# An LSTM with a mixture of experts: the f and g gates in one scale, and the two partial sums added by a reduction

### What is the reference?

```python
x = x + lstm(x, cond, Wx, Wh, b)      # x: (2, 1024, 256), hidden size 256
x = x + mixture(x, cond, ...)         # 2 shared experts, 8 routed ones, top 2

def step(carry, xw_t):                # 1024 steps, one after the other
    prev_h, prev_c = carry
    a = xw_t + prev_h @ Wh            # xw_t = x_t @ Wx + b
    i, f, o = sigmoid(a[:, :H]), sigmoid(a[:, H:2*H]), sigmoid(a[:, 2*H:3*H])
    g = tanh(a[:, 3*H:])
    next_c = f * prev_c + i * g
    next_h = o * tanh(next_c)
    return (next_h, next_c), next_h
```

### What does the change do?

The high weights stay as they are. A third fp16 copy of the hidden state is made in each step: ScalarE multiplies h_hi by 4096 (`h_hi_lo`) once h_hi is written, at the end of its part of the LSTM step and ahead of its part of the mixture. The `high` products take h_lo and this copy as their two columns, so both columns of f and g are in one scale. VectorE adds them with `tensor_reduce` over pairs, in place of the scan; the result is 4 numbers and no longer 8. The seeds of g, f and i, o get different factors (`seed_unit`), tanh of f and g has its own factor (`to_tanh_lo`). TensorE waits for one more semaphore ahead of `high`. On VectorE the operation that makes c_now moves from ahead of h_lo to behind it. The order of TensorE's products is the same.

```diff
@@ -115,7 +115,7 @@
         i_sum, o_sum = (parts[q].rearrange("p (c j) -> p c j", j=PARTS)[:, :, PARTS - 1] for q in (I, O))
         gf_seed = gates.rearrange("p (q n) -> p q n", n=BANK)[:, 0:O, 0:HC * PARTS]
 
-        g_sum, f_sum = (beside(q, HC * PARTS) for q in (G, F))
+        g_sum, f_sum = (beside(q, HC) for q in (G, F))
         tf = beside(F, HC, BESIDE + 32)
         fac, cs = (beside(I, HC * 3, BESIDE + 32 * j).rearrange("p (c j) -> p c j", j=3) for j in (0, 1))
         tc = beside(I, HC, BESIDE + 64)
@@ -164,20 +164,20 @@
         scale = sb("scale", [P, 4, 3])
         tops, s_wh, s_wx, s_xin = scale[:, 0, :], scale[:, 3, 0:1], scale[:, 3, 1:2], scale[:, 3, 2:3]
 
-        sc = sb("sc", [P, 7])
-        unit, two_unit, to_tanh, half_lo, s_wh_lo, wh_g, wh_g_lo = (sc[:, j:j + 1] for j in range(7))
+        sc = sb("sc", [P, 8])
+        unit, two_unit, to_tanh, half_h, s_wh_lo, wh_g, wh_g_lo, to_tanh_lo = (sc[:, j:j + 1] for j in range(8))
+        seed_unit = sb("seed_unit", [P, GATES])
         xw_scale = sb("xw_scale", [P, 2])
 
         largest = sb("largest", [P, MAX_OF])
         first_banks = (*(gates[:, q * BANK:(q + 1) * BANK] for q in (G, F)), up_sh, up_rt, xw_next, gates[:, O * BANK:(O + 1) * BANK])
         wh_times_lo = xw[:, TS * GATES:TS * GATES + KC * H4].rearrange("p (k n) -> p k n", k=KC)
-        hw0 = sb("hw0", [P, GATES])
-        hh = sb("hh", [P, KC, 2, B], F16)
-        h_lo, h_hi = hh[:, :, 0, :], hh[:, :, 1, :]
+        hw0, hw_zero = sb("hw0", [P, GATES]), sb("hw_zero", [P, GATES])
+        hh = sb("hh", [P, KC, 3, B], F16)
+        h_lo, h_hi_lo, h_hi = (hh[:, :, j, :] for j in range(3))
         h32 = sb("h32", [P, 2, HS, HC])
         seeds = sb("seeds", [P, 2, HS, GATES, PARTS])
 
-        part_fac = sb("part_fac", [P, HC, PARTS])
         addend = sb("addend", [P, HC, 3])
         c_now = sb("c_now", [P, HC])
         to = sb("to", [P, HC])
@@ -220,7 +220,7 @@
         s_lw0, s_eye, s_warm = sem("first_half_of_wh_loaded"), sem("eye_loaded"), sem("zeros_ready")
         s_row, s_one, s_top = sem("maxima_in_one_row"), sem("largest_of_all"), sem("largest_on_all_partitions")
         s_xwp0, s_xwc0 = sem("first_xw_product"), sem("first_xw_copied")
-        s_hhi, s_hlo = sem("h_hi_ready"), sem("h_lo_ready")
+        s_hhi, s_hlo, s_hhl = sem("h_hi_ready"), sem("h_lo_ready"), sem("h_hi_times_lo_ready")
 
         s_mul, s_mulio, s_sum, s_tanh = sem("f_g_multiplied"), sem("i_o_multiplied"), sem("f_g_c_summed"), sem("f_o_c_tanh")
         s_scan, s_seeded = sem("scan_operands_ready"), sem("i_seeds_in_place")
@@ -297,8 +297,9 @@
 
             def stage(q, first):
 
-                g.tensor_tensor(seeds[:, q % 2, :, :, 1].rearrange("p s g -> p (s g)"), xw[:, first],
-                                unit.broadcast_to([P, HS * GATES]), ALU.mult).then_inc(s_staged, 1)
+                g.tensor_tensor(seeds[:, q % 2, :, :, 1], xw[:, first].rearrange("p (s g) -> p s g", g=GATES),
+                                seed_unit[:].rearrange("p (o g) -> p o g", o=1).broadcast_to([P, HS, GATES]),
+                                ALU.mult).then_inc(s_staged, 1)
 
             def piece(q, tile):
 
@@ -310,7 +311,7 @@
                 pool.wait_ge(s_piece, 2 * q + 2)
                 g.tensor_tensor(h_part[:, q % 2].rearrange("p k (s b) -> p k s b", b=B),
                                 h32[:, q % 2, :, :].rearrange("p s (k b) -> p k s b", b=B),
-                                half_lo.rearrange("p (k s b) -> p k s b", k=1, s=1).broadcast_to([P, KC, HS, B]),
+                                half_h.rearrange("p (k s b) -> p k s b", k=1, s=1).broadcast_to([P, KC, HS, B]),
                                 ALU.mult).then_inc(s_added, 1)
                 pool.wait_ge(s_added, 2 * q + 1)
                 g.tensor_tensor(x_new[:, :, q * HS * B:(q + 1) * HS * B], h_part[:, q % 2],
@@ -323,7 +324,7 @@
                 take_back(pool, s_piece, 2 * PIECES)
                 take_back(pool, s_added, 2 * PIECES)
 
-            pool.wait_ge(s_scale, 5)
+            pool.wait_ge(s_scale, 8)
             stage(0, slice(GATES, (HS + 1) * GATES))
             for q in range(PIECES):
                 piece(q, 0)
@@ -357,22 +358,20 @@
                     act.wait_ge(s_hi, 4)
                 activation(dst, src, ACT.Identity, scale=by).then_inc(s_hi, 1)
 
-            act.wait_ge(s_scale, 6)
+            act.wait_ge(s_scale, 8)
             by_unit = nc.scalar.alloc_register("by_unit")
             nc.scalar.reg_load(by_unit, to_tanh[0:1, :].bitcast(U32))
-
-            def last_of(sums):
-
-                return sums.rearrange("p (c j) -> p c j", j=PARTS)[:, :, PARTS - 1]
-
-            def lstm(s):
+            by_unit_lo = nc.scalar.alloc_register("by_unit_lo")
+            nc.scalar.reg_load(by_unit_lo, to_tanh_lo[0:1, :].bitcast(U32))
+
+            def lstm(s, n, final=False):
 
                 act.wait_ge(s_sum, 3 * s + F_OF)
-                activation(tf, last_of(f_sum), ACT.Tanh, scale=by_unit).then_inc(s_tanh, 1)
+                activation(tf, f_sum, ACT.Tanh, scale=by_unit_lo).then_inc(s_tanh, 1)
 
                 act.wait_ge(s_sum, 3 * s + G_OF)
-                activation(addend[:, :, 0:2], last_of(g_sum).rearrange("p (c o) -> p c o", o=1).broadcast_to([P, HC, 2]),
-                           ACT.Tanh, scale=by_unit).then_inc(s_scan, 1)
+                activation(addend[:, :, 0:2], g_sum.rearrange("p (c o) -> p c o", o=1).broadcast_to([P, HC, 2]),
+                           ACT.Tanh, scale=by_unit_lo).then_inc(s_scan, 1)
 
                 act.wait_ge(s_mulio, 2 * s + I_OF)
                 activation(fac[:, :, 1], i_sum, ACT.Tanh, scale=by_unit).then_inc(s_scan, 1)
@@ -382,6 +381,10 @@
 
                 act.wait_ge(s_sum, 3 * s + C_OF)
                 activation(tc, cs[:, :, 2], ACT.Tanh, scale=0.5).then_inc(s_tanh, 1)
+
+                if not final:
+                    act.wait_ge(s_hhi, n + 2)
+                    activation(h_hi_lo, h_hi, ACT.Identity, scale=LO).then_inc(s_hhl, 1)
 
             def first_tile(s):
 
@@ -422,7 +425,7 @@
                 activation(x_part[0][:], x_sb[:, :, (tile + 2) * TT:(tile + 3) * TT], ACT.Identity, scale=s_xin).then_inc(s_parts, 1)
 
             for s in range(TS):
-                lstm(s)
+                lstm(s, s)
                 first_tile(s)
                 if s == SPLIT_HI[0]:
                     split_hi(0)
@@ -432,7 +435,7 @@
             for it in range(1, NT):
                 xw_at = xw[:, (it + 1) * (TS * GATES):(it + 2) * (TS * GATES)].rearrange("p (t g) -> p t g", g=GATES)
                 for s in range(TS):
-                    lstm(s)
+                    lstm(s, it * TS + s, it == NT - 1 and s == TS - 1)
                     mixture(s, xw_at)
                     if s == SPLIT_HI[1] and it < NT - 1:
                         split_hi(it)
@@ -485,11 +488,10 @@
             v.memset(x_part[1][:], 0.0).then_inc(s_warm, 1)
             link(v.memset(wx_part[1][:, 0, 0:BESIDE], 0.0))
             link(v.memset(seeds[:], 0.0))
-            link(v.memset(part_fac[:, :, 0], 0.0))
-            link(v.memset(part_fac[:, :, 1], 1.0 / LO))
             link(v.memset(ones[:], 1.0))
+            link(v.memset(hw_zero[:], 0.0))
             link(v.memset(c_now[:], 0.0))
-            link(v.memset(half_lo, 0.5 / LO))
+            link(v.memset(half_h, 0.5 / LO))
             link(v.memset(hh[:], 0.0))
             dve.wait_ge(s_lw0, 16)
             v.tensor_reduce(wmax[:, 0:1], wh_sb[:, 0, :], AX.X, ALU.max, apply_absolute_value=True).then_inc(s_setup, 1)
@@ -512,7 +514,12 @@
             for dst, by in ((wh_g, 2.0), (wh_g_lo, 2.0 * LO), (s_wh, 1.0), (s_wh_lo, LO), (unit, 2.0)):
                 v.tensor_scalar(dst, scale[:, 2, 0:1], 2.0 ** 13 * by, None, ALU.mult).then_inc(s_scale, 1)
             link(v.tensor_scalar(two_unit, scale[:, 2, 0:1], 2.0 ** 15, None, ALU.mult))
-            v.reciprocal(to_tanh, two_unit).then_inc(s_scale, 1)
+            v.tensor_scalar(seed_unit[:, 0:O * HC], scale[:, 2, 0:1].broadcast_to([P, O * HC]), LO * 2.0 ** 14, None,
+                            ALU.mult).then_inc(s_scale, 1)
+            v.tensor_scalar(seed_unit[:, O * HC:GATES], scale[:, 2, 0:1].broadcast_to([P, GATES - O * HC]), 2.0 ** 14, None,
+                            ALU.mult).then_inc(s_scale, 1)
+            link(v.reciprocal(to_tanh, two_unit))
+            v.tensor_scalar(to_tanh_lo, to_tanh, 1.0 / LO, None, ALU.mult).then_inc(s_scale, 1)
             dve.wait_ge(s_xwp0, 1)
             done[0] += 1
             v.tensor_copy(hw0[:, HC:GATES], acc_lg[:, HC:GATES]).then_inc(s_link, 1)
@@ -545,10 +552,12 @@
             dve.wait_ge(s_xwc0, MC)
             v.tensor_tensor(xw[:, 0:GATES], xw[:, 0:GATES], hw0[:], ALU.add).then_inc(s_xwc0, 1)
 
+            first_seed = gates.rearrange("p (q n) -> p q n", n=BANK)[:, :, 0:HC * PARTS].rearrange("p q (c j) -> p q c j", j=PARTS)
             dve.wait_ge(s_xwc0, MC + 1)
```

(24 more changed lines are left out.)

### What did one profiled run look like?

The page is one execution under the profiler, slowest core; times in us unless marked ns, Lnnn a source line. Parts: engine busy times, 40 slices in busy tenths (PEclk is TensorE's granted clock), DMA queues, the critical chain, the costliest instruction groups (busy, mean ns, idle before and its releaser), DMA issues.

```text
span 1881.0 us, 111282 instructions
## 1 busy us (share of the span) xinstructions
PE 1807.7 (96%) x45655; PEld 1605.0 (85%) x45655; DVE 1543.4 (82%) x13319; ACT 855.9 (46%) x5545; POOL 121.8 (6%) x404
## 2 busy tenths in 40 slices
PE   9999999999999999999999999999999999999999
PEld 8888888888888888888888888888888888888888
DVE  7888888888888888888888888888888888888885
ACT  4564444444444444444444444444444444444442
POOL 0000000000000000000000000000000000000000
PEclk9999999999999999999999999999999999999999
DMA  3300000000000000000000000000000000000000
GB/s 134 97 26 4 4 7 4 7 4 4 6 4 7 4 4 7 4 6 4 7 4 4 7 4 7 4 4 7 4 7 4 4 7 4 7 4 7 4 4 7
DMA packets 8448, 20.85 MB, mean 11 GB/s; under 512 B 1280, under 2 KB 5760, under 8 KB 7552
## 3 DMA queue, kind: packets, MB, share of 16 engines
q1 hardware_dynamic: 7504, 13.60, 2.2%
q10 hardware_dynamic: 432, 0.13, 0.0%
HBM read 11.63 MB, written 2.10 MB: 7 GB/s over the span
## 4 chain that ended last, share of the span: by engine, by line
DVE 44%; PE 41%; ACT 10%; issue 5%; DVEq 0%; PEldq 0%
PE gates L860 16%; DVE gates L676 8%; DVE gates L660 8%; ACT gates L371 7%; PE gates L878 7%; DVE to L692 7%; PE gates L867 6%; DVE addend L672 5%; DVE hh L697 4%; DVE gates L693 3%; DVE gates L688 3%; PE acc_lg L904 2%; PE up_rt L898 2%; PE gates L886 2%; DVE hid_rt L645 2%
## 5 line engine op out<-in xcount | busy, mean ns | idle before, releaser
L878 PE MATMUL gates<-hh,wh_lo 128*128 128x24 f16 x8184 | 783.1, 183 | 0.0
L878 PE MATMUL gates<-hh,wh_hi 128*128 128x24 f16 x8184 | 783.1, 183 | 0.0
L878 PEld LDWEIGHTS gates<-hh,wh_hi 128*128 128x128 f16 x8184 | 549.4, 96 | 0.0
L878 PEld LDWEIGHTS gates<-hh,wh_lo 128*128 128x128 f16 x8184 | 548.3, 95 | 0.0
L371 ACT ACTIVATE gates<-gates 128x4 f32<-128x4 f32 x1024 | 161.8, 158 | 825.2 <-DVE gates L660 824.8
L860 PEld LDWEIGHTS gates<-hh,wh_lo 128*128 128x128 f16 x8184 | 271.6, 96 | 266.6 <-DVE hh L697 264.7
L886 PE MATMUL gates<-hh,wh_small 128*128 128x2 f16 x8184 | 489.0, 164 | 0.0
L860 PE MATMUL gates<-hh,wh_lo 128*128 128x24 f16 x8184 | 380.3, 184 | 68.7 <-DVE hh L697 14.0
L660 DVE TENSOR_TENSOR_SCAN gates<-part_fac,gates 128x8 f32<-128x8 f32 x2048 | 295.6, 179 | 157.8 <-PE gates L867 132.4
L867 PE MATMUL gates<-hh,wh_hi 128*128 128x4 f16 x8184 | 370.3, 171 | 0.0
L886 PEld LDWEIGHTS gates<-hh,wh_small 128*128 128x128 f16 x8184 | 349.4, 96 | 0.0
(11 more groups left out here) (231 smaller groups left out, 2592.4 us busy)
## 6 DMA issues: line engine op xcount, KB each, us to landing
sw_sb<-sw SPq DMA_DIRECT2D x6, 512.0 KB, 4.0
rw_sb<-rw SPq DMA_DIRECT2D x2, 1024.0 KB, 5.7
rw_sb<-rw SPq DMA_DIRECT2D x4, 512.0 KB, 3.7
x_sb<-xT SPq DMA_DIRECT2D x1, 1920.0 KB, 9.5
outT<-osb SPq DMA_DIRECT2D x15, 128.0 KB, 2.2
wh_sb<-wh SPq DMA_DIRECT2D x2, 512.0 KB, 4.3
wx_sb<-wx SPq DMA_DIRECT2D x1, 1024.0 KB, 6.8
x_sb<-xT SPq DMA_DIRECT2D x1, 128.0 KB, 4.6
```

The costliest lines, as they stand in the source:

```text
L878: mm(copies(q, m, LOW_COPIES)[:, :, :, 1], part, hh[:, c, half:half + 1, :].broadcast_to([P, LOW_COPIES, B]), start=False, stop=False, ski ...
```

### How fast was the old version?

| | before |
|---|---|
| time, median of 3 | 1883.25 us (1883.18 to 1883.3) |
| span of the profiled execution | 1881.0 us |
| TensorE busy | 1807.7 us (96%) |
| TensorE weight load busy | 1605.0 us (85%) |
| VectorE busy | 1543.4 us (82%) |
| ScalarE busy | 855.9 us (46%) |
| chain that ended last | DVE 44%, PE 41%, ACT 10%, issue 5% |

### What happened to the run time?

Slower: a run takes 3.6% more time than it did.

| | before | after |
|---|---|---|
| time, median | 1883.26 us (1883.18 to 1883.3) | 1951.77 us (1951.48 to 1954.32) |
| ratio | 1 | 1.0364 (95% interval 1.035 to 1.0379) |
| span of the profiled execution | 1881.0 us | 1949.3 us |
| VectorE busy | 1543.4 us | 1584.7 us |
| ScalarE busy | 855.9 us | 1042.3 us |

A forecast was written before the change was run, and what follows sets the result against it. The prediction took the recurrence to bound the kernel, from h_hi through TensorE products, f sum, tanh and cell scan back to h_hi, about 1.79 us a step. It summed 1883 - 2 + 5 = 1886 us, range 1870 to 1897.

The forecast's parts named there:

- the extra wait: TensorE ahead of the high products: h_hi_lo ready at 938.91, products start at 938.95, so no cost, little margin.
- moving c_now behind h_lo: VectorE: i seeds and mixture work about 0.07 us later, costing 0.05 us in 120 hid_rt steps; 6 us, taken as 5.
- The reduction: The f sum from PSUM: estimated 160 ns against the scan's 179, so tanh f could start 19 ns sooner.
- the rival that kept the 19 ns (1871 us): ScalarE's own spacing, not TensorE, sets tanh i; 19 ns kept in 900 steps; faster by over 0.2% had 0.28.
- a second branch, TensorE's i products and tanh i, ends with the f branch: Ahead of the cell scan: tanh i waits for TensorE, whose products do not move, limiting the gain to 0 to 5 ns a step.
- the 2 us of gain: Whole run: 0 to 5 ns saved a step, counted as 2 us over 1,023 steps.

### Why was the prediction wrong?

The kernel was forecast at 1886 us and took 1951.8; 1,023 steps became 67 ns longer, and some 55 of the 68.5 us come from how waits are issued.

In the kernel after the lone one begins 37 ns after the copy's end, takes 51 ns, and the weight load follows 25 ns later. With h_lo and the copy counted on one semaphore, and nothing else changed, the kernel took 1906.9 us: 44.9 of the 68.5 us. Two runs without the copy show that it is the form and not the engine: the kernel before with a second wait on TensorE that is satisfied early took 1883.4 us, and with the same two waits in the other order, so that the open one stood alone, 1961.0 us. That such instructions may be inserted is stated in the Trainium skill, "Perfetto Trace Analysis", section "Identifying Dependency Chains", and the trace agrees, with 1,023 of them on TensorE for this wait.
- **Step that failed: the extra wait was priced at the copy's arrival alone.** The prediction put the new wait at "no cost, little margin", by the time at which the copy is ready. That time was about right: ScalarE's product takes 208 ns where 201 were allowed, and in the median step it still ends 21 ns before h_lo (0.401 against 0.422 us behind the start of h_hi). When the products neither read the copy nor waited for it the kernel took 1906.8 us, as with one semaphore. Missing was what a waiting instruction of its own costs, about 50 ns a step in seven steps of eight (1.850 against 1.801 us with one semaphore). In the eighth h_lo itself is late, for the next reason, and there the lone wait costs next to nothing more (1.883 against 1.882 us).
- **Step mis-sized: moving c_now behind h_lo.** It was put at 5 us, for 120 steps in which a long operation of the mixture (hid_rt, 410 ns) delays the f sum. Made alone in the kernel before, this move cost 14.8 us. The hid_rt part is there, with 29 ns and not 50, 3.5 us. The rest is the same mechanism again: in every eighth step c_now had stood between two waits of VectorE. Without it the wait for h, still open, stands alone, h_lo starts 76 ns later and the step is some 85 ns longer, about 11 us. With the two waits in the other order h_lo starts at 0.263 us in those steps and not at 0.337.
- **Term left out: the layout of the fp16 state.** A third column put the two halves of the hidden state 6 elements (12 bytes) apart, and the products of the high weights started wider. With 8 elements the median step fell from 1.796 to 1.786 us, some 10 us over the run. The products that read the second half of the state stand longer in the profile, whose ends of products are modelled (166 and 186 ns, against 164 and 174 with 8 elements). The Trainium skill, "SBUF — State Buffer", in its note on SBUF cachelines, has lines of 16 bytes and a penalty for an access that crosses to a new one. That would fit pairs which straddle a line at 12 bytes and not at 16. The size is measured; the mechanism is argued, as no run here changed the layout by itself.
- **Step mis-sized: the reduction.** It was to shorten the f sum by 19 ns, by the 152 ns of a small reduction in SBUF. From PSUM it took 175 ns, against 179 of the scan, so the rival that kept the 19 ns (1871 us) falls already because they were not there.
- **Step that held: a second branch, TensorE's i products and tanh i, ends with the f branch.** In all eight traces tanh i starts 201 to 203 ns behind the start of the very last i product in the median step, while its distance from the tanh before it goes from 74 to 81 ns: TensorE sets it, and not ScalarE's spacing. In the kernel before, the f branch (the addend) ends 1 ns behind tanh i in the median step, and the cell scan starts 33 to 35 ns behind the later of the two. From these ends I estimate that a shorter f sum alone could have given some 1 ns a step there. The layout shows the other side: with 6 elements tanh i ended 14 ns later than with 8, the f branch within 1 ns of the same time, and the step was 10 ns longer.
- **What is left.** With the one semaphore, VectorE's waits in the other order and the 8-element layout the kernel took 1886.5 us, ratio 1.0011 (1.0001 to 1.002) to the kernel before, which took 1884.2 us beside it. So the arithmetic of the change is worth next to nothing either way, and the 120 steps with hid_rt, 27 ns longer in that trace, account for the rest. The sum of the prediction, 1886 us, described about that kernel and not the one that was timed; that the two numbers agree to 0.5 us is partly luck, as the 2 us of gain were not found and the 5 us were 3.

The account from there is 44.9 us for TensorE's lone wait, about 10 for VectorE's, about 10 for the layout and 3 that remain: 68. The shares of the two that were undone together come from the steps of the traces and not from a run of each.

### What carries over to other kernels?

Count the waits ahead of each operation on the critical chain. Where two are needed, write first the one that is satisfied last, so that the lone one has long been satisfied. Where both are satisfied late, the order does not help: h_lo, the later by 21 ns, was already written first in the kernel after, and 44.9 us were lost. Then let both producers count up one semaphore, if neither can run a step ahead of the other, as here. An operation between two waits can be what keeps them apart, so a move past a wait is priced with the waits that then meet. When a tile of a few elements grows, look at the distance between its parts, not only at its size.

### What did the runs show of the hardware?

- A lone wait that was still open put the high products 89 ns later on TensorE (0.571 against 0.482 us behind h_hi, only the order of the waits changed) and the step 75 ns, and one on VectorE put h_lo 76 ns later. Its record is 51 ns on TensorE and 21 ns on VectorE. Satisfied early and passed while earlier products still ran, it cost nothing in 1,023 steps (0.9998, 0.9988 to 1.0008).
- ScalarE's product on four fp16 elements a partition, SBUF to SBUF, took 208 ns, and VectorE's reduction of 8 to 4 elements in PSUM 175 ns, near the 179 ns of a scan over all 8.
- With 12 bytes between the halves of the streamed operand, several of the eight high products followed one another 0.7 to 2.4 ns later than the 25.1 ns that they took with 8 or 16 bytes, and those that read the second half took 166 and 186 ns, not 164 and 174.
